# The band mask of a windowed-attention stage: from one extra matmul per unit to 40 rows of the score stacks

**Profiler page.** How to read it: one execution, slowest core, us unless ns; L and a number is a source line. 1 busy time by engine, 2 the same in 40 slices (tenths; PEclk the granted TensorE clock), 3 DMA queues, 4 the chain that set the end, 5 groups by cost and what they waited for, 6 DMA issues and landing times.

```text
span 217.6 us, 4819 instructions
## 1 busy us (share of the span) xinstructions
PE 176.6 (81%) x1698; PEld 132.6 (61%) x1698; DVE 117.8 (54%) x360; ACT 115.5 (53%) x270; POOL 65.9 (30%) x98
## 2 busy tenths in 40 slices
PE   2759769999998859996999977999972139999970
PEld 1427648776764535563567734899962029999970
DVE  6467585578793711251142469959645733656530
ACT  3766724587778754873456553442359005555440
POOL 8899002002600050000020020000060077777771
PEclk9988955699999985999699995899996557999998
DMA  4455355100001530153000089900000324222200
GB/s 121 116 147 168 87 164 183 32 2 4 7 4 35 159 109 3 28 169 98 3 0 3 4 310 319 236 2 3 0 3 0 97 73 108 81 65 64 60 19 0
DMA packets 19343, 16.79 MB, mean 77 GB/s; under 512 B 4110, under 2 KB 16642, under 8 KB 19320
## 3 DMA queue, kind: packets, MB, share of 16 engines
q1 hardware_dynamic: 17528, 13.82, 21.9%
q0 software_dynamic: 1232, 2.51, 4.6%
q10 hardware_dynamic: 560, 0.16, 0.3%
HBM read 8.40 MB, written 2.04 MB: 48 GB/s over the span
## 4 chain that ended last, share of the span: by engine, by line
PE 60%; DVE 11%; SPq 7%; DMA 7%; ACT 6%; issue 4%; POOL 3%; POOLq 0%; DVEq 0%; ACTq 0%
SPq L404 7%; PE ps L1041 7%; PE ps L1054 6%; PE ps L908 6%; PE ps L622 5%; PE ps L865 5%; DMA t_Ks<-t_parts 4%; PE ps L845 4%; PE ps L688 4%; PE ps L831 4%; PE ps L617 3%; PE ps L834 3%; DVE t_mx L1435 3%; PE ps L725 3%; PE ps L711 2%
## 5 line engine op out<-in xcount | busy, mean ns | idle before, releaser
L1347 ACT ACTIVATE t_v_pad<-ps,t_b_tile 128x128 f32<-128x128 f32 x60 | 17.1, 369 | 24.1 <-PE ps L1041 24.1
L1192 ACT ACTIVATE t_P<-ps 128x512 f32<-128x512 f32 x32 | 19.2, 601 | 17.8 <-PE ps L834 17.3
L1435 DVE TENSOR_REDUCE t_mx<-ps 128x4 f32<-128x512 f32 x32 | 21.8, 688 | 11.6 <-PE ps L688 11.1
L575 POOL TENSOR_SCALAR t_rstd<-t_mv 128x4 f32<-128x4 f32 (+2 forms) x5 | 1.4, 274 | 74.7 <-DVE t_mv L1508 74.7
L1166 ACT ACTIVATE t_P<-ps 128x512 f32<-128x512 f32 x32 | 18.9, 602 | 6.0 <-ACT t_negmT L1172 3.2
L592 POOL DMA_INDIRECT t_Qs<-z_dram,t_perm x15 | 14.8, 984 | 15.1 <-DVE t_perm L1699 10.8
L1041 PE MATMUL ps<-t_zsT,t_late 128*128 128x128 f32 x120 | 17.6, 294 | 0.0
L831 PE MATMUL ps<-t_bandb,t_identb 128*128 128x512 bf16 x32 | 13.8, 432 | 4.3 <-DMA t_Ks<-t_parts 4.3
L1568 DVE SCALAR_TENSOR_TENSOR t_Qs<-t_v_pad,t_mod,t_blend 128x128 f32<-128x128 f32 x64 | 17.1, 347 | 0.1
L603 POOL DMA_INDIRECT out_dram<-t_v_pad,t_perm x15 | 15.3, 1023 | 5.2 <-issue 4.3
L1054 PE MATMUL ps<-t_Ks,t_v_pad 128*128 x120 | 16.8, 283 | 0.0
(11 more groups left out here) (283 smaller groups left out, 359.8 us busy)
## 6 DMA issues: line engine op xcount, KB each, us to landing
t_Qs<-t_parts SPq DMA_DIRECT2D x24, 128.0 KB
t_Ks<-t_parts SPq DMA_DIRECT2D x24, 128.0 KB
t_Ks<-in_L_ffn_W_dram SPq DMA_DIRECT2D x1, 2048.0 KB, 9.6
z_dram<-t_rows SPq DMA_DIRECT2D x2, 258.0 KB, 3.6
t_rows<-in_fside_BxSxS_dram SPq DMA_DIRECT2D x2, 256.0 KB, 3.2
t_x_tok<-in_x_dram SPq DMA_DIRECT2D x2, 256.0 KB, 3.6
z_dram<-t_rows SPq DMA_DIRECT2D x2, 256.0 KB, 10.7
t_Qs<-z_dram,t_perm POOLq DMA_INDIRECT x15, 3.5
```

The costliest lines, as they stand in the source:

```text
L1192: act.activation(P[:, (UNITS + u) % 3, :], ps[u % 4][:, :], ACT.Sigmoid, scale=SCALE).then_inc(window_scores_read, 1)
L1435: dve.tensor_reduce(mx[:, b, 4 * g:4 * g + 4], MAX_BANKS[u % 2][:, :].rearrange("p (j t) -> p j t", j=4), AX.X, ALU.max).then_inc(max_scor ...
```

**Starting point.**

- Time, median of 3 runs: 217.97 us (216.35 to 219.1)
- The profiled execution: its time: 219.38 us
- Its span (first to last instruction): 217.6 us
- Busy: PE, ACT, DVE, POOL: 176.6, 115.5, 117.8, 65.9 us
- Mean granted clock of PE: 0.879 of full

**Reference program.**

```
x = x + windowed_attention(cross_attention(x, side, lengths))   # first half of the layer
x = x + expert_ffn(gated_ema(x))                                # second half

# windowed attention (sigmoid, no softmax), W = 16:
q, k, v = h @ wq.T, (h @ wkv.T)[k part], (h @ wkv.T)[v part]
tau[t, w] = sigmoid(q[t] . k[t-1-w] / sqrt(8)),  w = 0..15, zero where t-1-w < 0
msg[t]    = sum_w tau[t, w] * v[t-1-w]
y = LayerNorm(h + msg @ wo.T)
```

**Patch.** It does three things:

1. `WINDOW_AT` goes from step 43 to step 47. What hangs on it moves along: scores, values and output of all banded units, and the first work of the next stage (`FRONT_AT`, `HIDDEN_AT`). `HANDOFF` does not move.
2. The mask matmul of each unit goes, and the score matmuls read all 128 rows of the stacks. The mask is now part of the product: rows 96 to 127 hold an identity pattern (token modulo 32) against a table by residue, and the rows 1, 3, ..., 15 hold, per block of 16 tokens, a key indicator against a query table. Together these 40 rows add -1e30 (or a multiple) outside of the band and 0 inside.
3. POOL builds the four small tables instead of `bandb`, and SP lays them in: 16 copies of 128 KB for the rows 96 to 127 (per half four groups of four heads, keys and queries), each pair behind two more units of cross-attention scores, and four copies of 128 KB for the eight odd rows.

```
-        WINDOW_AT = UNITS + LAG_VALUES
+        WINDOW_AT = UNITS + LAG_OUT - 1
...
+            sp.wait_ge(band_ready, 4)
+            for k in range(2 * RESIDUE_PARTS):
+                half, part = divmod(k, RESIDUE_PARTS)
+                sp.wait_ge(scores_full, 2 * k + 2)
+                hs = slice(part * H // RESIDUE_PARTS, (part + 1) * H // RESIDUE_PARTS)
+                for stack, residue in ((Ks_all, key_residue), (Qs_all, query_residue)):
+                    sp.dma_start(stack[KROWS:128, half, hs], bc_mid(residue[:], H // RESIDUE_PARTS)).then_inc(residue_in[half], 16)
             for half in range(2):
 
                 sp.wait_ge(scores_full, G * HALF * (half + 1))
+                for stack, blocks in ((Ks, key_block), (Qs, query_block)):
+                    sp.dma_start(stack[BLOCK_ROWS, half], bc_mid(blocks[:], H)).then_inc(stack_in[half], 16)
                 for row in (RMASK, RSHIFT):
...
-            link(pool.memset(bandb[:], 0.0))
-            link(pool.affine_select(bandb[:], bandb[:], pattern=[[1, 128]], compare_op=ALU.is_ge,
-                                    fill=MASKED, base=-1, channel_multiplier=-1))
-            pool.affine_select(bandb[:], bandb[:], pattern=[[-1, 128]], compare_op=ALU.is_ge,
-                               fill=MASKED, base=WINDOW, channel_multiplier=1).then_inc(band_ready, 1)
+            link(pool.iota(residue_d[:, 0, :], pattern=[[1, 32]], base=0, channel_multiplier=-1,
+                           allow_small_or_imprecise_dtypes=True))
+            for k, least in enumerate((1 - WINDOW, 1, 1 + WINDOW)):
+                m = pool.tensor_scalar(residue_d[:, 1 + k, :], residue_d[:, 0, :], float(least), MASKED, ALU.is_ge, ALU.mult)
+            link(m)
+            link(pool.tensor_tensor(residue_d[:, 1, :], residue_d[:, 1, :], residue_d[:, 2, :], ALU.subtract))
+            link(pool.tensor_tensor(residue_d[:, 1, :], residue_d[:, 1, :], residue_d[:, 3, :], ALU.add))
+            pool.tensor_copy(query_residue[:].rearrange("p (n c) -> p n c", c=32), bc_mid(residue_d[:, 1, :], HT // 32))\
+                .then_inc(band_ready, 1)
+            pool.tensor_copy(key_residue[:].rearrange("p (n c) -> p n c", c=32), bc_mid(ident[0:32, 0:32], HT // 32))\
+                .then_inc(band_ready, 1)
+            for block, inside, outside, width in ((key_block, 1.0, 0.0, WINDOW), (query_block, 0.0, MASKED, 2 * WINDOW)):
+                tokens = block[:].rearrange("p (b t) -> p b t", b=HALF)
+                link(pool.memset(block[:], inside))
...
                 if u == 0:
                     pe.wait_ge(max_scores_read, G * NB)
                     pe.wait_ge(scores_read, G * NB)
-                    pe.wait_ge(band_ready, 1)
                 if b % HALF == 0 and g == 0:
-                    pe.wait_ge(stack_in[half_of(b)], 16 * (4 * NSLOT + 2))
+                    pe.wait_ge(residue_in[half_of(b)], 32 * RESIDUE_PARTS)
+                    pe.wait_ge(stack_in[half_of(b)], 16 * (4 * NSLOT + 4))
...
-                pe.matmul(bank[:, :], identb[:], bc_mid(bandb[:], 4), start=True, stop=False)
                 for j in range(4):
                     h = quad_head(g, j)
-                    m = pe.matmul(bank[:, j * T:(j + 1) * T], stacked(Ks, b, h), stacked(Qs, b, h), start=False,
-                                  stop=(j == 3))
+                    m = pe.matmul(bank[:, j * T:(j + 1) * T], stacked(Ks_all, b, h), stacked(Qs_all, b, h), start=True,
+                                  stop=True)
```

More of the change, by code:

```diff
@@ L50, in fused_layer @@
         identb = sb("identb", [128, 128], BF16)
-        bandb = sb("bandb", [128, 128], BF16)
+        residue_d = sb("residue_d", [32, 4, 32])
+        key_residue = sb("key_residue", [32, HT], BF16)
+        query_residue = sb("query_residue", [32, HT], BF16)
+        key_block = sb("key_block", [T // WINDOW, HT], BF16)
+        query_block = sb("query_block", [T // WINDOW, HT], BF16)
         onesb = sb("onesb", [128, 128], BF16)
@@ L81, in fused_layer @@
         Qs, Ks = Qs_all[0:KROWS], Ks_all[0:KROWS]
+        RESIDUE_PARTS = 4
+        BLOCK_ROWS = slice(1, 1 + 2 * (T // WINDOW), 2)
         w_dh = sb("w_dh", [128, 2, D])
@@ L333, in fused_layer @@
         x1_ready, xb_ready = sem("x1_ready"), sem("xb_ready")
-        band_ready = sem("band_ready")
+        band_ready, residue_in = sem("band_ready"), [sem(f"residue_in{i}") for i in range(2)]
         ema_ready, tau_ready, diff_ready, ema_exp = sem("ema_ready"), sem("tau_ready"), sem("diff_ready"), sem("ema_exp")
@@ L516, in _ @@
             pool.memset(empty_row[:], 0.0).then_inc(tile_zero, 1)
-            link(pool.memset(bandb[:], 0.0))
-            link(pool.affine_select(bandb[:], bandb[:], pattern=[[1, 128]], compare_op=ALU.is_ge,
-                                    fill=MASKED, base=-1, channel_multiplier=-1))
-            pool.affine_select(bandb[:], bandb[:], pattern=[[-1, 128]], compare_op=ALU.is_ge,
-                               fill=MASKED, base=WINDOW, channel_multiplier=1).then_inc(band_ready, 1)
+            link(pool.iota(residue_d[:, 0, :], pattern=[[1, 32]], base=0, channel_multiplier=-1,
[12 more added lines that the diff above has]
+                link(pool.memset(block[:], inside))
+                link(pool.affine_select(tokens, tokens, pattern=[[0, HALF], [1, T]], compare_op=ALU.is_ge, fill=outside,
+                                        base=0, channel_multiplier=-WINDOW))
+                pool.affine_select(tokens, tokens, pattern=[[0, HALF], [-1, T]], compare_op=ALU.is_ge, fill=outside,
+                                   base=width - 1, channel_multiplier=WINDOW).then_inc(band_ready, 1)
             pool.wait_ge(ld_braw, 16)
```

**Forecast.** Bounds: the wait chain through the second handoff, and PE's time per banded unit. Second half starting 5.0 earlier and taking 19.6, not 24.13, saves 9.5: 219.38 to 209.9, less 1.4 to the median, 208.5 us; range 205.9 to 213.6.

**After the run.** Faster: a run takes 3.0% less time than it did.

The changed kernel takes 211.5 us (median of four executions, 210.56 to 212.5), the kernel before 218.19 (median of four): ratio 0.970, 95% interval 0.963 to 0.978. It is 3% faster; 208.5 was forecast, inside 205.9 to 213.6. On two more chips the same kernel gave 211.07 (ratio 0.965, 0.959 to 0.970) and 210.93 (0.968, 0.961 to 0.974). Ratios leave out executions more than 1.5% above the fastest of their kernel and medians do not, so the two can differ by up to 1%.

A forecast was written before the change was run, and what follows sets the result against it.

The forecast's parts named there:

- Second handoff: Between cross attention and banded stage: `bq_1` starts at 81.7, SP's first issue moves from 89.80 to 84.3, 5.5 us earlier.
- PE and stack arrive together, with no stop: Ahead of the second half: PE and second stack arrive within 0.6 us; start at 97.8 instead of 102.79, 5.0 gained.
- The rival that the stop stays: At the second half's start: the stack lands last, PE stops, the clock falls; 210.5 us, chance 0.2.
- Second half: Banded stage's second half: 24.1, less 3.5 for masks and 1.6 for clock, plus 0.6 waiting at `x1T_0`, gives 19.6 us.
- The term of 1.6 for the clock: In the second half: without a PE stop ahead of it, the 3.2 us at half clock go, saving 1.6 us.
- The clock never returns: PE in the banded stage: without masks it waits more for sigmoids and stays at half clock; 226 us, chance 0.06.
- Shift rows: Rival, 45 to 57 us: three shift rows land beyond their 5.2 us, delaying cross attention; priced at nothing, chance 0.05.
- the rule in the prediction: Skill page on DMA: copies issued from different engines share 16 DMA engines and interleave, so shift rows do not escape.
- the tables' hiding place: On POOL: 14 table instructions, 4 to 12 us, fit in its 14.69 us of idle time before 36.73.
- the step to the median: From profiled execution to median: 1.4 us taken off 209.9, since the profiled 219.38 lay above the median 217.97.
- The four issues at 0.68 each: On SP before the second handoff: two block copies and two rows are over before 84.3, not on the path.
- DVE's work behind `pvtr_7` fits in there too: Ahead of the first banded unit: DVE's work fits in the 2.37 us in which PE stood still.

The follow-up runs named there:

- the tables later: The changed kernel with POOL's mask tables built behind its three pieces of `b_split`: 210.09 us, ratio 0.976; measured again 210.10, ratio 0.964.
- the kernels with four edits: Changed kernel, tables behind `b_split`, x plus beta1 sum behind `bv_1`, rows of ones before block copies, banded stage one step later: 210.11 us; with 20 extra matmuls 210.92.
- the later start alone: The kernel before with the banded stage begun four steps later, the mask still a matmul in each unit: 214.3 us, ratio 0.991.

**Why the prediction came out as it did.**

**The place and the sum were right.** From `bq_0` to the end of the banded stage the change gains 9.0 (61.1 to 52.0), where the prediction's steps add up to 9.5.

- *Second handoff.* Forecast: `bq_1` at 81.7, 15.9 behind `bq_0`; it came 16.1 behind. Its half clock was forecast (1.84 a projection; two took 3.71). SP's first issue came 2.75 behind `bq_1` (83.20 to 85.95), forecast 2.6.
- *PE and stack arrive together, with no stop.* Forecast 16.1 behind `bq_1`; 15.9 measured, none, none and 0.53 of a stop in three executions. The rival that the stop stays was near: in the kernels with mask rows and later start where `bq_1` ran at full clock it came back, 1.9 to 2.8.
- *Second half.* Forecast 19.6, measured 20.0: the 3.5 of the masks, no half clock, and 0.56 at `x1T_0`. A wait for a sigmoid in the last units (the chain of waits runs through ACT from 115.52 to 116.11) is part of the remaining 0.4. The term of 1.6 for the clock was right in kind: over all kernels with the mask rows the length is 20.0 where the stop was at most 1.32, and 21.4 to 22.4 where it was 1.9 or more.
- *128 rows.* Priced at nothing; 231 against 234 ns.
- *The clock never returns.* It returned at 88 and held, as the sum had it (87.4). Nor did the handoff fail to come earlier.
- *Shift rows.* From issue to landing 1.7, 2.8 and 4.8 now (least, median, most), against the earlier trace rows. The three that the prediction meant, issued near 47, 53 and 58 us beside the residue copies, took 2.5, 3.9 and 2.2; before they took 1.7, 3.4 and 2.0. In the ten other executions with these copies they took 1.7 to 2.6, 2.0 to 4.3 and 2.2 to 2.4. So the first and the third are mostly some tenths of a us slower, as the rule in the prediction says, the second is not told, and the 5.2 they have were not used up: sixteenth to last maximum take 20.33, before 20.32. The 4.8 is a row that the prediction did not think of, batch 6's at 63.0: it was issued while the block copies drained, and took 1.7 before.

```profile
DMA to landing us min/median/max: 1.7/2.8/4.8
```

**The step that failed is the tables' hiding place.** "POOL's tables ... POOL stood idle 14.69" looked at POOL alone, and not at whom POOL disturbs. Two instructions of DVE between its first maxima stretch by 0.55 in the change. And the clock came back 3.4 us later; with a first maximum 0.4 earlier, `bq_0` came 1.2 later. That is most of the gap between the 209.9 forecast for the profiled execution and its 211.43: 1.2 from the attention, 0.4 from the second half, 0.1 from the handoff, less 0.2 in the tail. How much of the 1.2 is the change's and how much that execution's stays open, as said above.

**A second failure lies in the step to the median.** 1.4 was taken off because the profiled execution of before was that much above its median. The profiled execution of after was at its median. So the 3.0 us by which 208.5 was too low are these 1.4 and the 1.5 above.

**Two terms were wrong and cost little by luck.** The four issues at 0.68 each: the rows of ones took 2.1 to 3.4, SP was free only 1.06 before it was needed. And "DVE's work behind `pvtr_7` fits in there too" left out POOL's sum, which stood at 78.55 in the kernel before and which the move brings together with the last product: 1.0 on the product, 0.75 on the distance. It costs nothing in the end, since a `bq_1` without that delay only makes PE stop for the stack.

**What to carry to other kernels.**

Where two chains arrive within a microsecond of each other, as PE and the second stack here, taking a delay off one of them buys nothing by itself; look at the other one's length first. POOL's idle time was not free here: in these kernels its instructions held up DVE's at four places, so look at what DVE does there before filling it. And a handoff on SP should have no slow copy right ahead of it: SP was held here behind copies that drained at 51 GB/s.

**What the runs showed that was not expected.**

- A DVE instruction of 0.17 us took 1.93, and one of 0.29 took 1.32, each ending 0.0 to 0.2 behind the POOL instruction of 2.35 that it met.
- The issue of a row of ones took 2.1 to 3.4 us on SP behind two copies of 0.125 MB to eight rows each, and 0.61 ahead of them. Copies of the same size and rows from another source ran at 184 GB/s instead of 51.
- PE at half clock can be as fast for the kernel as PE at full clock: where `bq_1` and `bk_1` together took 3.2 to 3.8 us the stop for the second stack was 0 to 1.3 us, and where they took 1.98 it was 1.9 to 4.0, and the second half began at half clock or fell to it within 0.7 us.
- The stretch at half clock from 26 to 28 us on lasted 13.6 us or 17.0 in thirteen executions, and 58.0 in a fourteenth, with the same code giving more than one of them (the tables later: 13.6 with the banded stage where the change has it, 17.0 in the kernels with four edits, which differ only behind that stretch; the later start alone: 13.6 and 58.0).
